# Softplus of the step sizes on GpSimd, the last root on ScalarE, and gate products on two row halves

**Profile.** The page is one execution under the profiler, slowest core; times in us unless marked ns, Lnnn a source line. Parts: engine busy times, 40 slices in busy tenths (PEclk is TensorE's granted clock), DMA queues, the critical chain, the costliest instruction groups (busy, mean ns, idle before and its releaser), DMA issues.

```text
span 285.4 us, 5424 instructions; the slowest of 8 cores (279.4 to 285.4 us)
## 1 busy us (share of the span) xinstructions
PE 266.4 (93%) x2174; PEld 170.6 (60%) x2174; DVE 104.5 (37%) x319; ACT 80.7 (28%) x217; POOL 32.8 (11%) x103
## 2 busy tenths in 40 slices
PE   0489999999999999999999999999999999999992
PEld 0468455555555555555556655556656699988650
DVE  0613111142233214113322233343242468678741
ACT  1112121111212221112221111222321348767342
POOL 7200000000000000000000001310000383000020
PEclk9998888888888888888888888999999999999998
DMA  6999999999999999999999999999999800000004
GB/s 168 320 331 334 316 339 340 339 340 341 339 343 331 344 340 341 336 332 336 332 333 338 341 340 336 341 332 342 324 331 291 222 37 2 0 2 1 2 0 148
DMA packets 12857, 75.67 MB, mean 265 GB/s; under 512 B 1696, under 2 KB 2080, under 8 KB 4896
## 3 DMA queue, kind: packets, MB, share of 16 engines
q1 hardware_dynamic: 12832, 75.32, 79.5%
HBM read 74.27 MB, written 1.05 MB: 264 GB/s over the span
## 4 chain that ended last, share of the span: by engine, by line
PE 91%; DMA 3%; ACT 2%; DVE 2%; issue 1%; POOL 0%; SPq 0%; DVEq 0%; ACTq 0%
PE CT_PS L1045 47%; PE S_PS L1067 8%; PE CTX_PS L1106 5%; PE PT_PS L1080 4%; PE C_PS L1072 3%; DMA X<-x 3%; PE S_PS L1265 2%; PE CTX_PS L1114 2%; PE CT_PS L1160 1%; PE GEN_PS L1265 1%; PE GEN_PS L1128 1%; PE S_PS L1167 1%; PE GEN_PS L1122 1%; PE CTX_PS L1303 1%; PE S_PS L1038 1%; PE S_PS L1122 1%
## 5 line engine op out<-in xcount | busy, mean ns | idle before, releaser
L1045 PE MATMUL CT_PS<-K,WKV 128*64 128x256 f32 x1024 | 141.7, 426 | 0.4 <-ACT CLT L901 0.4
L1045 PEld LDWEIGHTS CT_PS<-K,WKV 128*64 128x64 f32 x1024 | 75.1, 151 | 45.1 <-issue 8.8
L494 DVE TENSOR_REDUCE NEGMAX<-S_PS 128x1 f32<-128x257 f32 x32 | 13.4, 420 | 98.5 <-PE S_PS L1067 98.5
L867 ACT ACTIVATE PR<-S_PS,NEGMAX 128x257 f32<-128x257 f32 x32 | 15.2, 476 | 95.7 <-DVE NEGMAX L494 95.7
L860 ACT COPY CT<-CT_PS 128x256 f32<-128x256 f32 x32 | 11.9, 373 | 60.3 <-PE CT_PS L1045 60.3
L411 POOL COPY PL<-PR 128x1 f32<-128x1 f32 x32 | 5.9, 184 | 188.0 <-DVE PR L504 188.0
L1067 PE MATMUL S_PS<-CT,QB 128*128 128x257 f32 x64 | 24.3, 465 | 0.1
L1067 PEld LDWEIGHTS S_PS<-CT,QB 128*128 128x128 f32 x64 | 10.6, 210 | 11.1 <-issue 10.8
L1106 PE MATMUL CTX_PS<-PT,C 128*64 128x64 f32 x256 | 15.5, 247 | 0.0
L1080 PEld LDWEIGHTS PT_PS<-CONSTS,PR 128*128 128x128 f32 x64 | 6.8, 146 | 14.0 <-issue 10.8
L1080 PE MATMUL PT_PS<-CONSTS,PR 128*128 128x128 f32 x64 | 15.1, 322 | 0.0
(11 more groups left out here) (263 smaller groups left out, 285.4 us busy)
## 6 DMA issues: line engine op xcount, KB each, us to landing
K<-ctx SPq DMA_DIRECT2D x62, 1024.0 KB, 19.9
K<-ctx SPq DMA_DIRECT2D x4, 512.0 KB, 16.8
X<-x SPq DMA_DIRECT2D x2, 512.0 KB, 6.2
out<-XN SPq DMA_DIRECT2D x4, 256.0 KB, 2.6
WA<-wa SPq DMA_DIRECT2D x1, 784.0 KB, 19.9
TAPB<-taps SPq DMA_DIRECT2D x1, 616.0 KB, 20.6
WQ<-wq SPq DMA_DIRECT2D x1, 512.0 KB, 7.8
WQK<-wqk SPq DMA_DIRECT2D x1, 512.0 KB, 9.3
```

Of the source, the lines that this page charges most:

```text
L494: V.reduce_max(NEGMAX[:, i % 2:i % 2 + 1], S_PS[i % 2][:, 0:NKV], AX.X, negate=True).then_inc(max_made, 1)
L867: A.activation(PR[:, i % 2, :], S_PS[i % 2][:, 0:NKV], ACT.Exp, bias=NEGMAX[:, one], scale=1.0, accum_out=SUMS[:, one]).then_inc(exp_made, 1)
L1045: last = mm(CT_PS[i % 2][c * LKV:(c + 1) * LKV, 0:KMAIN], WKV[:, e, :], K[:, i % SLOTS, e, c, :], start=e == 0, stop=e == EC - 1)
```

**Starting point.**

| what | value |
|---|---|
| time, median of 2 runs | 286.91 us (286.79 to 287.03) |
| profiled execution, its own time | 287.24 us |
| its span, slowest core | 285.4 us (cores 279.4 to 285.4) |
| TensorE (PE) busy | 266.4 us, 93% |
| VectorE (DVE) busy | 104.5 us, 37% |
| ScalarE (ACT) busy | 80.7 us, 28% |
| GpSimd (POOL) busy | 32.8 us, 11% |
| chain that ended last | PE 91%, DMA 3%, ACT 2%, DVE 2%, issue 1% |

**Task.**

```python
x = x + xattn(layernorm(x), ctx)      # low-rank cross attention: 64 contexts of 257 keys
x = x + attn(layernorm(x))            # below
x = x + ffn(layernorm(x))             # below

# attn: down to 128, gelu, two layers of a two-way state scan, up to 1024
dt_fw = softplus(dt2[..., :NH] + dt_bias)
dt_bw = softplus(flip(dt2[..., NH:]) + dt_bias)
xBC   = silu(causal_conv(xBC, conv_w, conv_b))         # 7 taps
A     = -exp(A_log)
y     = shifted(scan(xs, dt_fw, A, B, C)) + shifted(flip(scan(flip(xs), dt_bw, A, ...)))
y     = y + xs * repeat(xs @ fcD_w.T + D, HD)
y     = rmsnorm(y * silu(z)) * norm_w @ out_w.T

# ffn: four experts of rank 16, two of them chosen by each row
gates = softmax(top 2 of flat @ Wr.T)
mid   = einsum('tf,erf->ter', flat, A)
delta = sum_e gates[e] * (mid[e] @ B[e]) * SCALE
```

**Patch.** GpSimd makes the softplus and the log decays but for the bias addition and one reciprocal. TensorE turns the second tile's rows before it makes the weights' mean, orders the low-rank products otherwise, and makes X0 in one product. VectorE's order changes in two places. ScalarE makes the last norm's reciprocal root with Ln and Exp. The transposed gates are made in both halves of the partitions, and each half of a delta product takes its own.

```diff
 # GpSimd
+            def step_sizes(y):
+                v, nv, m, na, diff, eq, den, e, ln, kept, r, f = (SP[:, n, :] for n in (0, 1, 2, 3, 4, 5, 6, 8, 7, 9, 10, 11))
+                made = SP_STEPS * y
+                pool.wait_ge(sp_step, made + 1)
+                pool.tensor_scalar(nv, v, 0.0, 2.0, ALU.max, ALU.mult).then_inc(sp_step, 1)
+                pool.wait_ge(sp_step, made + 2)
+                pool.tensor_tensor(na, v, nv, ALU.subtract).then_inc(sp_step, 1)
+                pool.tensor_scalar(m, v, 0.0, None, ALU.max)
+                pool.wait_ge(sp_exp, y + 1)
+                pool.tensor_scalar(diff, e, 1.0, 1.0, ALU.add, ALU.subtract).then_inc(sp_step, 1)
...
+                pool.tensor_scalar(eq, diff, 0.0, None, ALU.is_equal).then_inc(sp_step, 1)
...
+                pool.tensor_tensor(den, eq, diff, ALU.add)
+                pool.tensor_tensor(kept, eq, e, ALU.mult).then_inc(sp_step, 1)
...
+                pool.tensor_tensor(kept, kept, m, ALU.add)
+                pool.wait_ge(sp_step, made + 7)
+                pool.tensor_tensor(r, r, e, ALU.mult).then_inc(sp_step, 1)
...
+                pool.tensor_tensor(f, ln, r, ALU.mult).then_inc(sp_step, 1)
...
+                pool.tensor_tensor(DT[...], f, kept, ALU.add).then_inc(sp_step, 1)
...
+                pool.tensor_tensor(AD[...], DT[...], ANEG[...], ALU.mult).then_inc(ad_made, 1)
+            step_sizes(0)
             pool.wait_ge(mid_w_loaded, 48)
 ...                                    # WN * BUPC and three additions
+            step_sizes(1)
             for t in range(TILES):
                 pool.wait_ge(sqx_made, 2 * t + 1)
                 pool.tensor_scalar(VAR[:, t, 2:3], ...)
-                pool.tensor_scalar(VE[:, t:t + 1], VAR[:, t, 1 - t:2 - t], 1.0 / E, VAR[:, t, 2:3], ALU.mult, ALU.add).then_inc(var_made, 1)
-                power(2, t)
 # VectorE
-            def softplus(y, step): ...
-            def log_decays(y): ...
+            def steps_before(y): ...      # v = DT_PS + bias
+            def inverse(y): ...           # r = 1 / den
-                for step in range(1, SP_STEPS + 1):
-                    softplus(y, step)
-                    if 1 < step < SP_STEPS:
-                        tap(y, step - 2)
-                log_decays(y)
-                tap(y, TAPS - 1)
+                steps_before(y)
+                for n in range(TAPS):
+                    tap(y, n)
+                    if n == RECIPROCAL_AT:
+                        inverse(y)
...
-                skip_factors(y, 1)
                 scaled_products(y, 1)
                 both_ways(y, 1)
+                skip_factors(y, 1)
...
+                if y == 0:
+                    with_bias(1)
                 for g in range(GROUPS):
                     output(y, g)
                 if y == 0:
-                    with_bias(1)
                     shifted_low()
 # ScalarE
             copy_xt2(1, 0, PT_PS)
+            copy_xt2(1, 1, CTX_PS)
             copy_down(0, GEN_PS, NW)
-            copy_xt2(1, 1, CTX_PS)
...
-                rows = slice(t * NMID, (t + 1) * NMID)
                 act.wait_ge(mg_filled, t + 1)
-                A.copy(MGT[rows, :], MGT_PS[rows, 0:P]).then_inc(mgt_made, 1)
+                wait(act, delta_filled, 2 * t)
+                A.copy(MGT[:, :], MGT_PS[:, 0:P]).then_inc(mgt_made, 1)
+            def root(t):
+                act.wait_ge(sum_made, t + 1)
+                act.wait_ge(sqx_made, 2 * t + 2)
+                A.activation(LNV[:, t:t + 1], VAR[:, t, 1 - t:2 - t], ACT.Ln, bias=VAR[:, t, 2:3], scale=1.0 / E).then_inc(var_made, 1)
+                act.wait_ge(var_made, 2 * TILES + t + 1)
+                A.activation(RSTD[:, 2, t:t + 1], LNV[:, t:t + 1], ACT.Exp, scale=-0.5).then_inc(rstd_made, 1)
             squares(0, 0)
             squares(0, 1)
+            root(0)
             act.wait_ge(ls_made, 1)
             numerators_of_gates(0)
             squares(1, 1)
             squares(1, 0)
+            root(1)
+            numerators_of_gates(1)
             copy_gated(0)
-            numerators_of_gates(1)
             copy_gated(1)
 # TensorE
-            pe.wait_ge(wsum_step, WSUM_STEPS)
-            mm(WMEAN_PS[...], EMEANS, WSUM)
             pe.wait_ge(x_added, 3)
             transposes(PT_PS, X, 1, 0).then_inc(xt2_filled, 1)
-            down(0, GEN_PS, 6, EC, 0, NW, down_filled)
+            down(0, GEN_PS, 6, 7, 0, NW, down_filled)
             pe.wait_ge(x_added, 4)
             transposes(CTX_PS, X, 1, 1).then_inc(xt2_filled, 1)
-            inputs(0, H_PS[0])
+            down(0, GEN_PS, 7, EC, 0, NW, down_filled)
+            pe.wait_ge(wsum_step, WSUM_STEPS)
+            mm(WMEAN_PS[...], EMEANS, WSUM)
             for half in range(2):
                 pe.wait_ge(xt2_copied, 3 + half)
                 down(1, CT_PS[1], half * EC // 2, (half + 1) * EC // 2, 0, DM, down_filled)
-            down(1, LOW_PS, 0, 3, DM, NW, low_filled)
+            inputs(0, H_PS[0])
+            down(1, LOW_PS, 0, 2, DM, NW, low_filled)
             inputs(1, H_PS[1])
-            down(1, LOW_PS, 3, EC, DM, NW, low_filled)
+            down(1, LOW_PS, 2, 5, DM, NW, low_filled)
...
-                    last_dt = mm(DT_PS[of g], U[of g], INW[dt columns])
-                    last_x0 = mm(X0_PS[:, tokens(g)], INW[:, DIN:DIN + P], mine)
+                    last = mm(DT_PS[of g], U[of g], INW[dt columns])
+                mm(X0_PS[:, 0:TOK], INW[:, DIN:DIN + P], U[:, y, :, :]).then_inc(x0_filled, 1)
+                if y == 0:
+                    down(1, LOW_PS, 5, EC, DM, NW, low_filled)
...
-                mm(MGT_PS[rows, 0:P], MG[:, t, :], IDENT, start=True, stop=True).then_inc(mg_filled, 1)
+                for half in range(2):
+                    last = mm(MGT_PS[half * NMID:(half + 1) * NMID, 0:P], MG[:, t, :], IDENT, start=True, stop=True)
+                last.then_inc(mg_filled, 1)
...
-                rows = slice(t * NMID, (t + 1) * NMID)
+                pe.wait_ge(mgt_made, t + 1)
                 for half in (1, 0) if t else (0, 1):
-                    pe.wait_ge(mgt_made, t + 1)
+                    rows = slice(half * NMID, (half + 1) * NMID)
                     mm(X3_PS[t][half][:, :], MGT[rows, :], BT[rows, half * HALF:(half + 1) * HALF], start=False, stop=True)
```

More of the change, by code:

```diff
@@ L50 @@
 NBC = CROW + DST
-SP_STEPS = 8
+SP_STEPS, RECIPROCAL_AT = 10, 3
 NE, R = 4, 16
@@ L151, in program @@
         BM, CP = sb("BM", [DST, NB, L]), sb("CP", [DST, NB, L + 2])
-        SP = sb("SP", [P, 10, GROUPS * WAYS * NH])
+        SP = sb("SP", [P, 12, GROUPS * WAYS * NH])
         DT, AD = sb("DT", [P, GROUPS, WAYS, NH]), sb("AD", [P, GROUPS, WAYS, NH])
@@ L186, in program @@
         CMP, RANK = sb("CMP", [P, 2, TILES, NE, NE]), sb("RANK", [P, 6, TILES, NE])
-        MG, MGT = sb("MG", [P, TILES, NMID]), sb("MGT", [P, P])
+        MG, MGT, LNV = sb("MG", [P, TILES, NMID]), sb("MGT", [P, P]), sb("LNV", [P, TILES])
         def bank(name):
@@ L427, in _ @@
             shifts(1)
+            def step_sizes(y):
[8 more added lines that the diff above has]
+                pool.tensor_scalar(diff, e, 1.0, 1.0, ALU.add, ALU.subtract).then_inc(sp_step, 1)
+                pool.wait_ge(sp_step, made + 4)
+                pool.tensor_scalar(eq, diff, 0.0, None, ALU.is_equal).then_inc(sp_step, 1)
+                pool.wait_ge(sp_step, made + 5)
+                pool.tensor_tensor(den, eq, diff, ALU.add)
+                pool.tensor_tensor(kept, eq, e, ALU.mult).then_inc(sp_step, 1)
+                pool.wait_ge(sp_step, made + 6)
+                pool.tensor_tensor(kept, kept, m, ALU.add)
+                pool.wait_ge(sp_step, made + 7)
+                pool.tensor_tensor(r, r, e, ALU.mult).then_inc(sp_step, 1)
+                pool.wait_ge(sp_step, made + 8)
+                pool.wait_ge(sp_ln, y + 1)
+                pool.tensor_tensor(f, ln, r, ALU.mult).then_inc(sp_step, 1)
+                pool.wait_ge(sp_step, made + 9)
+                pool.tensor_tensor(DT[:, :, :, :].rearrange("p g w h -> p (g w h)"), f, kept, ALU.add).then_inc(sp_step, 1)
+                pool.wait_ge(sp_step, made + SP_STEPS)
+                pool.tensor_tensor(AD[:, :, :, :].rearrange("p g w h -> p (g w) h"), DT[:, :, :, :].rearrange("p g w h -> p (g w) h"),
+                                   ANEG[:, :].unsqueeze(1).broadcast_to([P, GROUPS * WAYS, NH]), ALU.mult).then_inc(ad_made, 1)
+            step_sizes(0)
             pool.wait_ge(mid_w_loaded, 48)
@@ L441, in _ @@
                 pool.tensor_scalar(VAR[:, t, 2:3], VAR[:, t, t:t + 1], 1.0 / E, EPS, ALU.mult, ALU.add).then_inc(sum_made, 1)
-                pool.wait_ge(sqx_made, 2 * t + 2)
-                pool.wait_ge(sum_made, t + 1)
-                pool.tensor_scalar(VE[:, t:t + 1], VAR[:, t, 1 - t:2 - t], 1.0 / E, VAR[:, t, 2:3], ALU.mult, ALU.add).then_inc(var_made, 1)
-                power(2, t)
         @block.vector
@@ L625, in _ @@
             with_bias(0)
```

(28 more changed lines are left out.)

**Forecast.** After the key stream TensorE was taken to bound the kernel (PE for 91% of the span's chain of waits). From 286.9 us, 0.4 for the scan layers and 1.5 for the tail were subtracted: 285.0 us, range 284.0 to 286.3.

**Effect.** New time over old: 0.984, so faster.

| | before | changed |
|---|---|---|
| time, median, first comparison | 286.76 us (284.05 to 307.60) | 282.15 us (280.35 to 285.07) |
| ratio, 95% interval | | 0.984 (0.979 to 0.989) |
| the same two kernels again, second comparison | 286.36 us | 284.06 us, ratio 0.992 (0.989 to 0.996) |
| profiled execution, its own time | 287.24 us | 283.94 us |
| its span, slowest core | 285.4 us | 282.2 us |

By the medians the kernel became faster by 4.6 us in the first comparison and by 2.3 us in the second.

The account below looks back on a forecast made before the run.

Parts of the forecast that it names:

- Delta products side by side: Tail: the two halves' delta products run side by side, so one of each pair, 0.86 and 0.87 us, disappears.
- The root on ScalarE: Tail: ScalarE's logarithm and exponential take about 0.6 us against GpSimd's 1.01: -0.4 us, mostly reaching only the second tile.
- the tail's -1.5 us: Tail, all on the chain: 1.7 us of gains, of which the output transfers give back about 0.3: -1.5 us.
- The outputs: End of the tail: the four output transfers, closer together, give back about 0.3 us of the gain.
- X0 in one product: Scan layers: two 128-column products of 0.32 us become one 256-column product of 0.43 us: 0.21 us a layer, 0.4 in all.
- The softplus on GpSimd: Scan layers: buys nothing by itself; log decays perhaps 1 us later, mostly absorbed by waits: 0 to -0.1 us with the bias addition.
- The start of the sum: Whole kernel: the forecast subtracts its gains from a time before the change of 286.9 us.

**Why the prediction was wrong.**

**The main cause.** The kernel is faster because of its tail alone: each pair of delta products runs side by side on two halves of TensorE's rows, the last root is made on ScalarE, and an instruction load no longer falls among the outputs. With the tail's part alone on the kernel before, it took 283.7 us against 286.5 us; with everything but the tail it took 286.5 us. From the first mix (VectorE's first instruction that adds the layers' result, times a gate, to the scan's input, with which the tail begins) to the last copy ahead of the outputs, the changed kernel needs 11.10 us instead of 12.82 us on every core, and the outputs end 0.5 to 0.6 us sooner behind it. That is 2.3 us. The prediction said 1.9 us, made up otherwise, and a kernel time of 285.0 us, where 282.15 us was measured.

**Delta products side by side: right.** The prediction took one product of each pair, 0.86 and 0.87 us, off the chain. The pairs took 1.05 + 0.86 and 1.12 + 0.87 us on the chain before and take 1.13 and 1.18 us now. The timeline of the changed kernel shows both halves in the same time:

```profile
275.08 0.69 PE L1441 MATMUL PT_PS<-BT,MGT 64*128 64x512 f32 x1
275.08 0.18 PEld L1441 LDWEIGHTS GEN_PS<-BT,MGT 64*128 64x128 f32 x1
275.08 0.69 PE L1441 MATMUL GEN_PS<-BT,MGT 64*128 64x512 f32 x1
```

The Trainium skill (TensorEngine Tiling (Array Packing), Key Properties) says that different tiles of the array can load weights and multiply in parallel. The trace agrees: two products of 64 rows by 512 columns start at 275.08 us together. With this part alone on the kernel before, first mix to last copy fell by 0.96 us only, since the root on GpSimd then held the second tile.

**The root on ScalarE: right in its steps, undercounted in the sum.** The prediction gave it 0.4 us, mostly for the second tile. From the end of the first tile's squares to the gates' exponential it is 0.71 us instead of 1.09. But the tail's -1.5 us hold only about 0.1 us of it (1.7 + 0.1 - 0.3). Alone it brought 0.17 us, since the first tile's products then held TensorE; beside the parallel products it brought 0.76 us (11.86 to 11.10 us). The prediction's total from first mix to last copy, -1.8 us, is near the measured -1.72 us only because both parts were made: 0.76 us of it came with the root and not with the products alone. The prediction did not see that, and so far its total is luck.

**The outputs: a step that failed.** The prediction said that four transfers closer together give back about 0.3 us. They give back more: where no instruction load fell among them, the end behind the last copy took 2.7 to 2.8 us with the old spacing and 3.3 to 3.7 us with the new, in means of the cores. But in the kernel before, an 8 KB instruction load of ScalarE (a DMA that fetches the next part of its program) fell among the outputs, and the last 8 of 512 packets ended 0.8 to 1.8 us after the rest, one behind another from the moment the load had ended. Six unused copies on ScalarE, with nothing else changed, moved the load ahead of the outputs and cut the end from 3.93 to 2.69 us. The changed tail has more instructions on ScalarE, and the load lies about 6 us ahead of the last packet. So the outputs gave -0.6 us where +0.3 was written. The Trainium skill (Runtime: NRT & Kernel Launch, Instruction fetch mechanics) calls the cost of crossing a block of instructions "mostly hidden". The trace agrees for ScalarE, whose last copy was over when this load ran; but the outputs behind the load were not spared, and that cost 1.2 us.

**X0 in one product: a second step that failed.** X0 is one of the scan's inputs, which TensorE makes beside the step sizes. The prediction took 0.21 us a layer from two products of 0.32 us against one of 0.43 us. The wide product took 0.53 us, and the step-size products, of eight columns each, no longer stand between long ones: their four took 0.51 us where two pairs had shown 0.17 and 0.12 us. The loads of their four weights, which nothing long now covers, took 0.52 us. Step sizes and X0 together went from 0.93 to 1.04 us in layer 0 and from 1.12 to 1.11 us in layer 1. The term was 0, not -0.4. This is read from the traces; no run undid the X0 product alone.

**The softplus on GpSimd: no gain was right, its delay was not.** The prediction expected that GpSimd's log decays (the step sizes times A) would come perhaps 1 us later than VectorE's. From the bias addition to the log decays VectorE needed 3.82 us (237.38 to 241.20) and GpSimd needs 3.98 us (235.87 to 239.85). Counted from the end of the second tile's values, they came 0.6 us sooner than before. Nothing of either was on the chain: the scan stage took 37.86 us before and 37.89 us after.

**The start of the sum: the step that put the measured time out of reach.** The prediction subtracts from 286.9 us as if the clocks of the cores stayed as they were. With its two failed terms mended (0 for X0, -0.6 for the outputs, and the tail's chain at 1.72) the sum is 286.9 - 2.3 = 284.6 us, and 282.15 us would still have been missed. The stages account for 2.3 us of the 4.6 us between the medians. The other 2.3 us belong to no instruction of the change that these runs could find: when the same two kernels were compared again, they took 286.36 and 284.06 us (ratio 0.992), and by like clocks they differed by 2.3 us where two cores had a granted clock of 0.89 of the full one and by 2.0 us where none had. In the first comparison, seven of twelve executions of the changed kernel had all cores near full clock and took 280.4 to 282.8 us; the others, with cores at 0.89, took 283.9 to 285.1 us. Of the ten times of the kernel before, eight lie between 286.3 and 287.4 us and one at 284.05 us; their clocks are not on record, but its profiled execution, with four cores at 0.89, took 287.24 us. If the eight are of that kind, it was the mix of executions that made 2.3 us into 4.6. That is an inference, and whether the code has any part in how often the clock drops stays open.

**What to carry to other kernels.**

Two paths that run beside each other and meet hide each other's gains. Price a change to one of them with the other as it will be, since here the parts alone gave 0.96 and 0.17 us and together 1.72 us. Before joining products into a wider one, look at the narrow products between them: here those of eight columns showed 0.12 us a pair between products of 128 columns and 0.51 us for two pairs behind one another. Where the end of a kernel is output transfers, look in the DMA view for an instruction load among them: moving an engine's code by a few instructions took 1.2 us off the end. And where cores differ in granted clock, compare executions of like clocks before a difference is put down to the code.

**What the runs showed of the hardware.**

**An instruction load among the last outputs.** Where ScalarE's 8 KB load started within 3 us of the last packet (the kernel before, and the changed kernel with the tail put back), the last 8 of 512 packets ended 0.8 to 2.6 us after all others, and the load's own packet took 0.6 to 2.2 us. Where it started more than 4 us ahead of the last packet (the other five kernels), the last 3% of the packets came within 0.4 us of the others, and the load took 0.3 to 0.6 us. With the tail put back, the end behind the last copy ran from 3.34 to 5.05 us between cores of one execution.

**Cores of one die at different clocks.** In one execution of the kernel before, cores 2 and 3 had a granted clock of 0.81 from 40 to 160 us, and cores 4 and 5 too, while the other two of each die showed 0.99 to 1.00 over the whole span or near it. The slow ones ended the second tile's values 3.3 to 5.2 us later than the others of their die.

**VectorE held up by GpSimd.** The wait for the step sizes moved GpSimd's large products and additions of the weights to 239.8 to 243.9 us, under the decays of layer 0. The lines of the decays, the kernel before and then the changed one (min/median/max in ns):

```profile
L666 DVE TENSOR_TENSOR K<-AD,CONSTS x4: 678/682/684, 241.5 to 258.8; 128x512 f32<-128x512 f32 x4
```

```profile
L668 DVE TENSOR_TENSOR K<-AD,CONSTS x4: 681/972/1559, 239.9 to 257.4; 128x512 f32<-128x512 f32 x4
```

Two products of the same shape took 2.74 us together instead of 1.28 us while GpSimd ran, and 1.28 us again in layer 1, where it did not. Counted from the end of the second tile's values, the decays started 0.9 us sooner than before (10.07 against 10.95 us) and ended 0.6 us later (12.81 against 12.23 us). The Trainium skill (SBUF — State Buffer, SBUF: two separate sides) says that VectorE with two inputs in SBUF and a reading GpSimd take a shared pair of ports by exclusive lock. The trace fits, and on GpSimd's side too: the smaller two of its three additions there went from 0.43 and 0.31 us to 0.76 and 0.86 us. The largest went from 1.63 to 1.10 us; in the kernel before it had run beside another addition of VectorE, which took 1.53 us there and 1.22 us in the changed kernel. No run moved GpSimd's products alone. It cost nothing here, as TensorE was the one waited for.
